# Six layers of windowed attention and gated layer: one loop over all tiles in place of two blocks per layer

### What is the reference?

```python
def attn_layer(x, Wqkv, qs, ksc, Wo):          # 16 heads of 64, window 32
    q, k, v = split(x @ Wqkv, 3)
    q, k = l2norm(q) * qs, l2norm(k) * ksc
    q = q * cos * scale + rotate_half(q) * sin * scale
    k = k * cos / scale + rotate_half(k) * sin / scale
    return local_attention(q, k, v) @ Wo       # each query sees itself and the 32 keys before
def ffn_layer(x, g, bln, W1, b1, W2, b2):      # 128 -> 2 x 341 -> 128
    a, gate = split(layernorm(x, g, bln) @ W1 + b1, 2)
    return a * gelu(gate) @ W2 + b2
for l in range(6):
    x = attn_layer(shift_tokens(x), ...) + x
    x = ffn_layer(shift_tokens(x), ...) + x
```

### What was edited?

The two blocks and the loop around them become one block for all layers. Each engine runs `slot` for tile after tile, numbered on across the layers: tiles 0 to 3 of the first layer, then a loop of five passes over tiles 4 to 19, where 16 to 19 are the next layer's 0 to 3, then the rest. In the four slots after a chunk's four attention tiles the gated layer of that chunk runs in pieces. The pieces use the two banks of `psC` in turn with the attention; the class `Turns` lists the order.

TensorE, one slot (`beside` issues the piece that belongs to that place; `gate_up` is one product of 512 columns, `down` three):

```diff
+            def beside(region, layer, n, place):
+                step = n % 4, place
+                if step == (0, "v"):
+                    normed_in(region, layer, n)
+                elif step == (1, "Q"):
+                    normed_back(region, layer, n)
+                elif step == (1, "v"):
+                    gate_up(region, layer, n, 0, 1)
...
+                elif step == (3, "q"):
+                    down(region, layer, n)
+            def slot(region, layer, n, project_next=True, scores_next=True, ffn=True):
+                if project_next:
+                    project(layer, n + 2, "v")
+                    project(layer, n + 2, "k")
+                pe.wait_ge(exp_done, tile(layer, n) + 1)
+                for g in range(2):
+                    transpose4(take(region, layer, n, f"p{g}"),
+                               lambda j: prob[:, 4 * g + j, :, :].rearrange("p e j -> p (e j)"))
+                if ffn:
+                    beside(region, layer, n, "p")
+                if project_next:
+                    project(layer, n + 2, "q")
+                if ffn:
+                    beside(region, layer, n, "Q")
+                values(region, layer, n)
+                if ffn:
+                    beside(region, layer, n, "v")
+                if scores_next:
+                    hats(region, layer, n)
+                if ffn:
+                    beside(region, layer, n, "q")
+                pe.wait_ge(norm_done, tile(layer, n) + 1)
...
+                if scores_next:
+                    scores(region, layer, n)
+                dst = take(region, layer, n, "w")
...
+            with pe.Fori(0, LAYERS - 1) as layer:
+                for n in range(4, 20):
+                    slot("body", layer, n)
```

VectorE, one slot:

```diff
+            def slot(region, layer, n, project_next=True, scores_next=True, ffn=True, attend=True, shifted=True):
+                f = n % 4
+                if ffn and f == 1:
+                    ffn_offsets(layer, n)
+                if attend:
+                    row_sums(layer, n)
+                if project_next:
+                    rotate(layer, n + 2, "k")
+                    norms(layer, n + 2, "k")
+                    if n == 13 and region == "body":
+                        weights_lo(layer + 1, "v")
+                        weights_lo(layer + 1, "k")
+                if ffn and f == 2:
+                    for i in range(2):
+                        gated(region, layer, n, i)
+                if attend:
+                    weighted(region, layer, n)
+                if ffn and f == 2:
+                    gated(region, layer, n, 2)
+                if project_next:
+                    rotate(layer, n + 2, "q")
+                    if ffn and f == 3:
+                        ffn_out(region, layer, n)
+                    norms(layer, n + 2, "q")
...
+                if ffn and f == 0:
+                    ffn_statistics(region, layer, n)
+                if shifted and f == 0:
+                    shifted_lo(layer, n // 4 + 1)
+                if scores_next:
+                    subtract_maximum(region, layer, n + 1)
+                if attend:
+                    residual(region, layer, n)
```

```diff
 def norms
-                    link(n, nc.vector.tensor_reduce(ss[:, x, :], ..., AX.X, ALU.add))
-                    nc.vector.tensor_scalar(ss[:, x, :], ss[:, x, :], 1e-24, None, ALU.max).then_inc(s.ss_done, 1)
+                dve.wait_ge(pchain, START + 3 * (2 * (tile(layer, n) - START) + x - 2) + 3)
+                nc.vector.tensor_reduce(ss[:, x, :], ..., AX.X, ALU.add).then_inc(ss_done, 1)
 def finish (GpSimd)
-                    pool.wait_ge(s.ss_done, START + count + 1)
-                    nc.gpsimd.tensor_tensor(rn[:, x, :], ss[:, x, :], m.minus_half[:, 0:H], ALU.pow).then_inc(s.pchain, 1)
-                    pool.wait_ge(s.rot_done, START + count + 1)
-                    nc.gpsimd.tensor_tensor(t1[:, x, :], t1[:, x, :], t2[:, x, :], ALU.add).then_inc(s.pchain, 1)
+                pool.wait_ge(ss_done, START + count + 1)
+                pool.wait_ge(rot_done, START + count + 1)
+                nc.gpsimd.tensor_tensor(t1[:, x, :], t1[:, x, :], t2[:, x, :], ALU.add).then_inc(pchain, 1)
+                nc.gpsimd.tensor_scalar(ss[:, x, :], ss[:, x, :], 1e-24, None, ALU.max).then_inc(pchain, 1)
+                pool.wait_ge(pchain, START + 3 * count + 2)
+                nc.gpsimd.tensor_tensor(rn[:, x, :], ss[:, x, :], m.minus_half[:, 0:H], ALU.pow).then_inc(pchain, 1)
+                pool.wait_ge(pchain, START + 3 * count + 3)
...
 def slot (GpSimd)
+                if project_next:
+                    pool.wait_ge(tr_ps, turns.number(region, layer, n - 1, "q1", "all") if region == "first" or n > 4
+                                 else turns.entering(region, layer, "all") - 3)
+                    finish(layer, n + 2, "k")
+                    finish(layer, n + 2, "q")
+                if 7 <= n < 15 and region == "body":
+                    table(layer + 1, n - 7)
+                if ffn and n % 4 == 0:
+                    pool.wait_ge(fstat_done, chunk(layer, n // 4 - 1) + 1)
+                    nc.gpsimd.tensor_tensor(rstd[:, :], veps[:, :], m.minus_half[:, 0:T4], ALU.pow).then_inc(frstd_done, 1)
```

More of the change, by code:

```diff
@@ L147, in _ @@
             nc.gpsimd.memset(m.ones[:, :], 1.0)
-            nc.gpsimd.memset(m.xa[:, 0:1], 0.0)
-            nc.gpsimd.memset(m.xa[:, 1 + N:], 0.0)
-            nc.gpsimd.memset(m.xb[:, 0:1], 0.0)
+            for b in range(B):
+                nc.gpsimd.memset(m.xa[:, b * (S + 1):b * (S + 1) + 1], 0.0)
+                nc.gpsimd.memset(m.xb[:, b * (S + 1):b * (S + 1) + 1], 0.0)
             nc.gpsimd.memset(m.branchT[:, :], 0.0).then_inc(zeros, 1)
[L153 to L156, removed]
+            pool.wait_ge(const_in, 5 * 16)
+            nc.gpsimd.tensor_tensor(m.rot[:, :, :, :], m.rot_base[:, :, :, :], spread(m.rot_scale[:, :, :], 1, S // P),
+                                    ALU.mult).then_inc(zeros, 1)
             pool.wait_ge(dchain, 3)
@@ L189, in _ @@
                 act.wait_ge(xnT_ps, 4 * (c + 1))
-                nc.scalar.activation(m.xa[:, 1 + c * CH:1 + (c + 1) * CH], psT[:, c, :], ACT.Copy)\
+                first = c * CH + c * CH // S + 1
+                nc.scalar.activation(m.xa[:, first:first + CH], psT[:, c, :], ACT.Copy)\
                     .then_inc(xT_ready, 1)
@@ L563, in _, with __init__, number, through @@
             add_out(use(PAIRS, 1), -1)
+class Turns:
[3 more added lines that the diff above has]
+    BY_DVE = ("w", "U0", "U1", "U2", "Y")
+    def __init__(self):
+        first = [(-1, name) for name in ("k0", "k1", "q0", "q1")]
+        first += [(n, name) for n in range(4) for name in self.ATTENTION]
+        body = [(n, name) for n in range(4, 20) for name in self.WITH_FFN[n % 4]]
+        last = [(n, name) for n in range(4, 20) for name in self.WITH_FFN[n % 4]
+                if n < 15 or n == 15 and name[0] not in "kq" or n > 15 and name[0] in "FBGUY"]
+        self.regions = {"first": first, "body": body, "last": last}
+    def number(self, region, layer, n, name, whose):
+        turns = self.regions[region]
+        i = turns.index((n, name))
+        return self.through(region, layer, i, whose)
+    def through(self, region, layer, i, whose):
+        def count(turns):
+            return sum(whose == "all" or (name in self.BY_DVE) == (whose == "dve") for _, name in turns)
+        done = START + count(self.regions[region][:i + 1])
+        if region == "first":
+            return done
+        return layer * count(self.regions["body"]) + count(self.regions["first"]) + done
+    def entering(self, region, layer, whose):
+        return self.through(region, layer, -1, whose)
+    def bank(self, region, n, name):
+        return self.regions[region].index((n, name)) % 2
+    def emptied(self, region, layer, n, name):
+        i = self.regions[region].index((n, name))
+        if i >= 2:
+            who = "dve" if self.regions[region][i - 2][1] in self.BY_DVE else "act"
+            return who, self.through(region, layer, i - 2, who)
+        if region == "first":
+            return None
+        who = ("act", "dve")[i]
+        return who, self.entering(region, layer, who)
@@ new lines, in windowed_layers @@
+        w_hi = sb("w_hi", [P, 3 * W], F32R)
+        w_lo = sb("w_lo", [P, 3 * W], F32R)
+        wo = sb("wo", [P, PAIRS, D])
+        w1 = sb("w1", [P, 2 * FFN_IN])
+        w2 = sb("w2", [P, NF, D])
+        cols = sb("cols", [P, 3 + 2 * NF])
+        KT = sb("KT", [P, 2, PAIRS, WIN + P])
+        v = sb("v", [P, 2, 2, PAIRS * DH])
+        xs_hi = sb("xs_hi", [P, 2, CH], F32R)
+        xs_lo = sb("xs_lo", [P, 2, CH], F32R)
+        sq = m.x[:, :, :].rearrange("p t d -> p (t d)").rearrange("p (x w) -> p x w", x=2)
@@ new lines, in windowed_layers @@
+        t1 = sb("t1", [P, 2, W])
+        t2 = sb("t2", [P, 2, W])
+        ss = sb("ss", [P, 2, H])
+        rn = sb("rn", [P, 2, H])
```

(122 more changed lines are left out.)

971 lines of the change are left out of this document (384 added, 587 removed).

### What does the profiler show before the change?

The page is one execution under the profiler, slowest core; times in us unless marked ns, Lnnn a source line. Parts: engine busy times, 40 slices in busy tenths (PEclk is TensorE's granted clock), DMA queues, the critical chain, the costliest instruction groups (busy, mean ns, idle before and its releaser), DMA issues. The chain is left out here.

```text
span 3895.4 us, 102400 instructions
## 1 busy us (share of the span) xinstructions
PE 3234.1 (83%) x39684; PEld 2067.7 (53%) x39684; DVE 2851.3 (73%) x4400; ACT 1822.0 (47%) x2727; POOL 2338.4 (60%) x1146
## 2 busy tenths in 40 slices
PE   5898898688778877876887788778865999999989
PEld 2444444366547655763675477467632444444378
DVE  3667667598669857985896689588855777777767
ACT  2555555344334533442443344344422766766633
POOL 3444434388558846872885588478723777777700
PEclk9999999899889988998998899989977999999999
DMA  1000000122212212221221122122200000000000
GB/s 38 7 5 5 7 5 5 41 66 59 61 41 65 61 37 62 65 54 46 60 65 55 45 61 65 38 63 59 54 22 6 3 3 3 3 3 3 3 21 27
DMA packets 86861, 135.13 MB, mean 35 GB/s; under 512 B 19937, under 2 KB 34273, under 8 KB 85729
## 3 DMA queue, kind: packets, MB, share of 16 engines
q1 hardware_dynamic: 86752, 133.50, 12.9%
HBM read 31.71 MB, written 1.05 MB: 8 GB/s over the span
## 5 line engine op out<-in xcount | busy, mean ns | idle before, releaser
L1055 POOL TENSOR_TENSOR bt_rn<-bt_ss,minus_half 128x16 f32<-128x16 f32 x180 | 526.7, 2926 | 230.7 <-DVE bt_ss L965 221.4
L487 POOL TENSOR_TENSOR a_prob<-a_prob,a_scale 128x1024 f32<-128x1024 f32 (+1 forms) x192 | 278.2, 1466 | 408.7 <-DVE a_scale L538 207.4
L1057 POOL TENSOR_TENSOR bt_t<-bt_t 128x1024 f32<-128x1024 f32 x180 | 426.7, 2371 | 0.0
L888 ACT ACTIVATE bt_prob<-bt_sc 128x1024 f32<-128x1024 f32 x96 | 101.5, 1057 | 634.0 <-DVE bt_sc L979 634.0
L700 POOL TENSOR_TENSOR bt_hat<-bt_t,bt_rn 128x1024 f32<-128x1024 f32 x180 | 342.8, 1905 | 27.4 <-POOL bt_t L1057 19.9
L1635 ACT ACTIVATE c_prob<-c_psS 128x2048 f32<-128x2048 f32 x128 | 240.4, 1878 | 215.9 <-DVE c_pairs L1745 134.0
L1675 POOL TENSOR_TENSOR c_acc<-c_acc,c_pairs 128x1024 f32<-128x1024 f32 x96 | 228.2, 2377 | 82.9 <-DVE c_pairs L1745 82.9
L764 PE MATMUL bt_psC<-ident,bt_prob 128*128 128x128 f32 x768 | 129.0, 322 | 177.3 <-ACT bt_prob L888 177.2
L438 ACT ACTIVATE a_prob<-a_psS,a_nmax 128x512 f32<-128x512 f32 (+3 forms) x384 | 219.4, 580 | 119.7 <-DVE a_nmax L512 119.7
L1516 PE MATMUL c_psS<-c_Q,c_K 64*128 64x512 f32 x1032 | 259.3, 621 | 3.4 <-ACT c_prob L1635 3.4
L1527 PE MATMUL c_psO<-c_prob,c_V 128*64 128x512 f32 x1024 | 246.4, 601 | 13.5 <-DVE c_heads L1734 13.5
(11 more groups left out here) (245 smaller groups left out, 8076.5 us busy)
## 6 DMA issues: line engine op xcount, KB each, us to landing
bt_win<-b_v SPq DMA_DIRECT2D x576, 128.0 KB
bt_win<-b_v SPq DMA_DIRECT2D x384, 64.0 KB
b_w_raw<-in_b_wqkv SPq DMA_DIRECT2D x7, 1536.0 KB, 6.5
b_wo<-in_b_wo SPq DMA_DIRECT2D x7, 512.0 KB, 7.2
e_w_gu<-in_e_gate_up SPq DMA_DIRECT2D x18, 128.0 KB, 2.0
b_w<-in_b_w SPq DMA_DIRECT2D x6, 341.0 KB, 3.0
a_wb<-in_a_wqkv SPq DMA_DIRECT2D x9, 192.0 KB, 2.4
a_wa<-in_a_wqkv SPq DMA_DIRECT2D x9, 192.0 KB, 2.4
```

Source lines behind the costliest of these rows:

```text
L487: nc.gpsimd.tensor_tensor(prob[:, i % 4, :, c * CH:c * CH + n], prob[:, i % 4, :, c * CH:c * CH + n], spread(scale[:, i % 2, c, :], 2, n), ...
L1055: nc.gpsimd.tensor_tensor(rn[:, x, :], ss[:, x, :], m.minus_half[:, 0:H], ALU.pow).then_inc(s.pchain, 1)
L1057: nc.gpsimd.tensor_tensor(t1[:, x, :], t1[:, x, :], t2[:, x, :], ALU.add).then_inc(s.pchain, 1)
```

### How fast was the old version?

| | before |
|---|---|
| time, median of 3 executions | 3895.91 us (3895.56 to 3900.99) |
| profiled execution, time | 3897.53 us |
| profiled execution, span | 3895.4 us |
| mean granted TensorE clock | 0.941 of full speed |
| TensorE (PE) busy | 3234.1 us, 83% |
| VectorE (DVE) busy | 2851.3 us, 73% |
| GpSimd (POOL) busy | 2338.4 us, 60% |
| ScalarE (ACT) busy | 1822.0 us, 47% |

### What was predicted before the run?

TensorE was to bound each tile at 16.3 us, 18.0 us with hand-offs and a table reload. The stage was 95 x 18.0 + 25 = 1735 us instead of 2073, 338 us less: 3558 us, range 3450 to 3690 us.

### Faster or slower?

Change in run time: -3.5%.

| | before | after |
|---|---|---|
| time, median of four executions | 3896.93 us (3895.56 to 3900.99) | 3761.71 us (3757.01 to 3765.03) |
| profiled execution: time, span | 3897.53 us, 3895.4 us | 3757.01 us, 3755.2 us |
| mean granted TensorE clock | 0.941 | 0.953 |

The ratio is 0.965, with a 95% interval of 0.9634 to 0.9667: faster by 3.5%, or 135 us, where 338 us were forecast; 3761.71 us lies above the range of 3450 to 3690 us.

What follows compares the result with a forecast made beforehand.

Steps and rivals of the forecast that it cites:

- The seams: Between the six layers: five stretches of 103 us, less the 16.8 us tile each contains, are removed, 431 us.
- a tail of about 25 us: End of the stage: the last gated layer shrinks to one chunk, about half of its 47 us.
- A tile of 18.0 us: In the layers' tile loop: TensorE limits at 16.3 us; with hand-offs on two shared banks and a table reload, 18.0 us.
- The attention alone: Each tile's attention: about 13.9 us of TensorE, plus hand-offs, charged 15.6 us in all.
- The gated layer: Its work spread over the attention tiles: 39 us of TensorE, 2.4 us a tile.
- The prediction's mechanism: In each tile: TensorE's 2.4 us of extra work runs in order between exponential and scores and lengthens the tile.
- The way to the other side: Tile loop: waits at shared banks and late GpSimd make tiles 22 us, kernel 3938 us; chance of slower 0.04.

### Why was the prediction right in its direction and wrong in its size?

**The seams: right, but for a small remainder.** The prediction took five seams (the gated layer's block and the ramp to the next layer's first tile, 103 us together), less the tile in each, for 431 us, and a tail of about 25 us for the last gated layer. The ramps between layers are gone from the trace, and the tail is 21 us. What is left of a seam is the jump to the head of the loop: the first slot behind it takes 26.5 to 27.4 us, where the same slot entered without a jump took 22.1, so about 20 us over four jumps.

**A tile of 18.0 us: wrong; this step failed.** The prediction made it of TensorE's work as the limit, 13.9 us for attention and 2.4 us for the gated layer, and 1.7 us for hand-offs, table reloads and the two shared banks. A slot, one tile's turn on every engine, takes 20.2 us, and 95 x 2.2 us = 211 us are the whole miss of 204 us and a little more. TensorE is not at its limit: it is busy 270 of 322 us in the loop. Two terms were too small.

*The attention alone* was charged 13.9 + 1.7 = 15.6 us. With the gated layer left out the kernel took 3396.7 us (one execution) and a slot 16.66 us, so about 100 us of the miss are here. TensorE stops for "issue", that is without a wait that the profile shows, in the middle of groups of products, 120 us in all in that run. That straight-line code brings such stops is shown by the old kernel with nothing but TensorE's tile loop written out: 3940.0 against 3897.2 us, its "issue" waits in the first layer up from 3.0 to 15.1 us, its instruction traffic from 1.51 to 4.55 MB. How much of the 100 us the stops make, no run isolated. The trace of the kernel without gated layer suggests nearly all: its 52 slots with a stop of over 0.8 us average 17.5 us, the 43 others the 15.6 us that were charged. That compares slots with different work, and a floor is near, since GpSimd is busy 15.4 of the 16.9 us of a slot in that kernel's loop. The Trainium skill, "Runtime: NRT & Kernel Launch", section "Instruction fetch mechanics", says that the engine streams a long program by itself, that the cost of a block boundary is mostly hidden, and that kernels prefer full unrolling where possible; here the measurement differs, by 43 us for one engine's loop.

*The gated layer* was charged 95 x 2.4 us and the tail of 25 us, 253 us; it costs 3761.7 - 3396.7 = 365 us, about 110 more. That is also more than the 6 x 47 = 282 us that it took as blocks of its own: running it beside the attention gained nothing in itself. The gain of the change is the ramps of 56 us: 5 x (56 - 16.8) = 196 us, less the 83 us by which the gated layer grew, plus 14 us by which 95 bare slots of 16.66 us are shorter than old tiles of 16.8 us, plus 8 us by which the first residual comes earlier (802.0 instead of 810.0 us). That makes about the 135 us measured. Of the 365 us,

- 81 us are two orders of work that the prediction didn't price. VectorE formed the lower part of the shifted tokens in front of the maximum, 5.2 us for its two halves by their medians where the shortest take 1.36 us; GpSimd took the layer norm's power last, while VectorE's row sums stood behind a tiny operation that needs it. With the subtraction moved to GpSimd alone the kernel took 3737.4 us, with the power moved forward alone 3709.6 us, with both 3680.3 us, inside the forecast range, though its slots still take 19.3 us and not 18.0. The prediction had only an estimate of 1.5 us of VectorE's work per tile for all of the gated layer.
- about 117 us are the products (an estimate: with three quarters of their columns left out the kernel took 3674.1 us, 88 us less). The prediction's mechanism, TensorE's extra work in order between exponential and scores, is real; of the 228 us that its 2.4 us a tile make, for these products and the gated layer's transposes together, the products show about half in the time.
- the rest, about 167 us, is what is left by subtraction, and no run tells it apart. Candidates are the turns at the two banks, the trip of the tokens through ScalarE and back (TensorE waits 43 us for it even with both orders changed), and ScalarE's table reloads, 1.28 us each in the trace.

The slow subtraction is VectorE against GpSimd's long operations: a half takes 0.67 to 0.69 us with GpSimd at rest or at its power, and 2.4 to 2.8 us in the median of the loop, where all 36 long ones began beside an addition or multiplication of 128x1024 and ended 0.54 to 0.56 us after it. When the layer norm's power moved forward and ran beside the subtraction, its second half fell from 2.78 to 0.69 us in the median. The Trainium skill, "SBUF — State Buffer", section "Who interferes with whom", says that a VectorE instruction with two inputs in SBUF contends with a GpSimd instruction that reads SBUF; the trace agrees for GpSimd's 128x1024 operations, with these numbers, and shows no such delay beside its powers of 128x16 and 128x4. The change put a long read of two SBUF operands in front of the maximum, for which all that follows waits; none of the VectorE rows from which the prediction worked has two long operands in SBUF.

**The way to the other side: named, and half real.** It was waiting at the banks and on a late GpSimd, up to 22 us a tile. The first two slots of each four do take 22 us, the other two 18 to 19. The late GpSimd is in the trace: VectorE waits 86.5 us in all for the layer norm's power. What the banks cost was not measured.

So the main cause of the outcome: five seams of 103 us were removed, worth 431 us and 26 us more at the tail, and 95 x 3.4 = 323 us of that was given back as longer slots, 20.2 us instead of the 16.8 us of a tile before. The slots are longer because the gated layer costs 365 us beside the attention, where it took 282 us in blocks of its own, and because the attention's own slot, with TensorE's code no longer in a short loop, stayed at 16.7 us.

### What carries over to other kernels?

Work moved beside a loop of hand-offs is free only where the engine has idle time *and* the piece does not stand in front of what the loop waits for; price every piece by its place in each engine's order, and read the whole chain of the piece (here layer norm: ScalarE, TensorE, VectorE, GpSimd, ScalarE, TensorE) as one more loop. Give a pipeline's bare loop a run of its own, since the duration of its slots without the added work says at once which half of a miss is whose. When a loop is written out, look at the instruction queue's bytes, at waits for issue and at the first slot behind a jump before trusting durations that were read in the short loop.

### What did the runs show of the hardware?

- VectorE's subtraction of two SBUF operands, 64x512: 0.68 to 0.69 us with GpSimd at rest, 0.69 us beside GpSimd's power of 128x16, and in the median 2.4 to 2.8 us in a loop where it mostly met GpSimd's additions and multiplications of 128x1024, 3.5 to 4 times as long. Each of the 36 long halves ended 0.54 to 0.56 us after the GpSimd operation that was running when it began.
- With TensorE's 14 tiles written out, the instruction queue moved 278 packets in place of 92, and TensorE stopped for up to 1.9 us inside groups of small products.
- A stop of TensorE can cost twice: after 2.29 us without work the granted clock was 0.51 over the 7 us around its end and behind it, nearly all of them at the lower of its two levels, and the 16 records of transposes in that stretch took 3.77 us where 8 took 1.09 us one slot earlier. Not every stop does: in that run the clock was at its lower level for a microsecond or more of the 7 us behind 27 of the 66 stops of over 0.8 us.
